# Edge products of the spline layer's first tiles made in the mean layer's edge stage and kept in HBM; spline messages summed in plain fp32

## The chip, the cores and the metric

The kernel runs on one core of one Trainium2 chip, in one launch. The metric is device time in microseconds (us), as the median of several runs. The engines of the core are TensorE (PE; PEld is its weight load), VectorE (DVE), ScalarE (ACT), GpSimd (POOL) and SyncE (SP), and 16 DMA engines that serve the queues of SyncE, ScalarE and GpSimd.

## The reference

Four graph layers over 2500 nodes of 256 features and 80000 edges sorted by destination. Each layer's output is added to x and normalised. Two layers matter here: the first (a mean of gathered rows) and the edge part of the second (spline).

```python
# layer 0 (mean)
sums = segment_sum(x[src], dst)
aggr = sums / maximum(counts, 1.0)[:, None]
out = aggr @ W_l.T + x @ W_r.T + b_r
...
# layer 1 (spline): edge_attr is 80000 x 384, e does not depend on x
e = edge_attr @ W_edge.T + b_edge
h = x @ W_node.T + b_node
msg = e * h[row]
agg = segment_sum(msg, col)
```

## The kernel before

The edges lie in 625 tiles of 128. A step of every edge stage handles a pair of tiles (G = 2) whose destinations fall in one window of 128 nodes. There are PAIRS = 332 steps, and every buffer of a step has R = 4 slots. The stages run one behind the other, each in its own block, with a barrier between them: setup, edges_mean, nodes_mean (with the layer norm and the projection to h_table), edges_spline, nodes_spline, the ball layer, the gate layer. In a block each engine runs its own list of instructions in the order written, and semaphores tie the lists. Nothing is scheduled by a planner.

**edges_mean.** For pair u ScalarE writes the two columns of source indices (set_indices, L345), once the sum of pair u-4 is done. GpSimd gathers 128 rows of x per tile (L354, two indirect DMAs a pair). VectorE makes the two one-hot matrices (L361). TensorE multiplies one-hot by rows into a PSUM bank (L417, two fp32 matmuls, two records each in the trace), and VectorE adds the bank to the node sums agg (L369), two pairs later. SyncE has nothing to do in this stage.

**edges_spline.** SyncE loads the pair's edge_attr (L659, 2 x 128 x 384 fp32, 384 KB), once the products of pair u-4 are done. TensorE multiplies it by W_edge (L732, six fp32 matmuls, twelve records). VectorE adds the bias (L695), makes the one-hots (L361) and multiplies by the gathered rows of h_table (L701). For the segment sum the message is split in two: ScalarE rounds it to fp32r (L674, high), VectorE subtracts that (L707, low), and TensorE sums both parts with four fp32r matmuls (L742), two pairs behind the products. VectorE adds to agg (L369) three pairs behind. Indices (L345) wait for the message of pair u-4, in the same ScalarE list as L674.

split_bias (L606) is a helper that the gate layer uses: it rounds a bias to a high and a low row for a matmul with a matrix of ones.

## Time and profile before

| | |
|---|---|
| median of 3 runs | 4867.71 us (4855.47 to 4880.73) |
| span of the profiled execution | 4857.2 us, 98590 instructions |
| PE busy, share of the span | 3901.8 us, 80% |
| DVE | 3321.0 us, 68% |
| POOL | 2645.6 us, 54% |
| ACT | 2048.2 us, 42% |
| DMA, mean | 131 GB/s |

The span runs from the first to the last instruction of one profiled execution. That execution's own time beside its span isn't listed apart from the three runs. Busy shares are means over stages of different kinds. The mean layer's edge stage lies from about 64 to 900 us of the span, the spline layer's from 1050 to 2088, the ball layer's from about 2350 to 3260, the gate layer's from about 3500 to 4760. Within a stage the steps repeat, so a few steps or one grouped view tell its pace. Busy time of PE is modelled, since matmuls are pipelined: records start closer together than they last.

### The profile page before, as it was taken

The numbers are of one execution on the slowest core, as the hardware profiler recorded it, in microseconds if no ns is written. First come the engines' busy times: TensorE is split into PE (matmuls) and PEld (weight loads), VectorE is DVE, ScalarE is ACT, GpSimd is POOL, SyncE is SP. The second block draws the span as 40 slices with busy tenths as digits, with TensorE's granted clock in tenths as the row PEclk, the third lists the DMA queues.
The fourth block names the chain that finished last, engine by engine and source line by source line (L and its number), as shares of the span: only waits on it lengthen the run. The fifth ranks groups of instructions, "written<-read, shape, count | busy, mean of one in ns | idle before, by whom it ended". The sixth has DMA issues, their size and how long they took to land. (4 is left out here: it accounts for less than half of the span.)

```text
span 4857.2 us, 98590 instructions
## 1 busy us (share of the span) xinstructions
PE 3901.8 (80%) x19650; PEld 3218.2 (66%) x19651; DVE 3321.0 (68%) x10349; ACT 2048.2 (42%) x6323; POOL 2645.6 (54%) x2771
## 2 busy tenths in 40 slices
PE   4777777669999999967466777762599999999993
PEld 2444444448888888856355555551299999999993
DVE  3333333348888888888577777776388888888887
ACT  0000000112222222255688888886155555555552
POOL 5777777326666666610566766650144444554441
PEclk6666666889999999989799999996799999999996
DMA  4333333137777777700333333330266655656652
GB/s 132 104 105 105 105 104 105 41 94 212 213 212 212 213 212 211 213 22 0 94 97 94 99 97 97 96 83 1 78 173 171 171 171 171 173 170 172 172 172 65
DMA packets 355292, 635.32 MB, mean 131 GB/s; under 512 B 59461, under 2 KB 245709, under 8 KB 355157
## 3 DMA queue, kind: packets, MB, share of 16 engines
q0 software_dynamic: 149696, 437.90, 34.2%
q1 hardware_dynamic: 205461, 196.23, 12.1%
q14 instruction: 124, 1.02, 0.1%
q8 instruction: 11, 0.18, 0.0%
HBM read 620.83 MB, written 13.06 MB: 131 GB/s over the span
## 5 line engine op out<-in xcount | busy, mean ns | idle before, releaser
L369 DVE TENSOR_TENSOR agg<-agg,l_seg 128x257 f32 (+1 forms) x1332 | 554.9, 417 | 684.9 <-PE l_seg L417 545.2
L354 POOL DMA_INDIRECT l_rows<-p_table,l_idx x664 | 631.2, 951 | 662.0 <-ACT l_idx L345 557.6
L732 PE MATMUL l_prod<-we,l_attr 128*128 128x256 f32 x3984 | 924.6, 382 | 15.3 <-DMA l_attr<-in_ea 15.3
L354 POOL DMA_INDIRECT l_rows<-h_table,l_idx x664 | 684.8, 1031 | 359.4 <-ACT l_idx L345 247.3
L354 POOL DMA_INDIRECT l_rows<-x_table,l_idx x672 | 636.8, 948 | 366.3 <-ACT l_idx L345 188.5
L732 PEld LDWEIGHTS l_prod<-we,l_attr 128*128 128x128 f32 x3984 | 733.8, 190 | 106.0 <-DMA l_attr<-in_ea 15.7
L417 PE MATMUL l_seg<-l_rows,l_hot 128*128 128x257 f32 x1328 | 611.6, 609 | 227.9 <-DMA l_rows<-in_x,l_idx 214.3
L354 POOL DMA_INDIRECT l_rows<-in_x,l_idx x664 | 629.6, 948 | 219.2 <-issue 195.9
L417 PEld LDWEIGHTS l_seg<-l_rows,l_hot 128*128 128x128 f32 x1328 | 354.0, 294 | 485.2 <-issue 250.8
L1627 PE MATMUL l_p_core<-w,l_hidT 128*128 128x256 f32 x2656 | 626.9, 379 | 0.0
L1196 PE MATMUL l_seg<-l_scaled,l_hot 128*128 128x257 f32 x1344 | 401.8, 424 | 266.4 <-ACT l_scaled L1018 206.5
L345 ACT ACTIVATE l_idx<-src_t 128x2 int32 (+1 forms) x1339 | 259.1, 194 | 772.7 <-PE l_seg L417 759.9
L1627 PEld LDWEIGHTS l_p_core<-w,l_hidT 128*128 128x128 f32 x2656 | 504.4, 190 | 65.6
L674 ACT ACTIVATE l_high<-l_msg 128x512 fp32r<-128x512 f32 x332 | 209.3, 631 | 794.5 <-DVE l_msg L701 794.5
L361 DVE TENSOR_SCALAR l_hot<-iota,rel_t 128x128 fp32r<-128x128 f32 (+1 forms) x1992 | 522.9, 324 | 2.0 <-PEq L1733 0.9
L1196 PEld LDWEIGHTS l_seg<-l_scaled,l_hot 128*128 128x128 f32 x1344 | 243.7, 201 | 349.1 <-ACT l_scaled L1018 322.6
L1548 ACT ACTIVATE l_gate<-l_gsum 128x512 f32<-128x512 f32 x332 | 209.9, 632 | 552.9 <-DVE l_gsum L1584 552.9
L1073 DVE CUSTOM_DVE_ANT_0 l_junk<-l_rows,l_base 128x256 f32<-128x256 f32 x672 | 279.7, 417 | 97.7 <-PE l_base L1189 76.4
L695 DVE TENSOR_TENSOR l_edge<-l_prod,l_bias 128x512 f32<-128x512 f32 x332 | 229.7, 692 | 165.6 <-PE l_prod L732 165.6
L1018 ACT ACTIVATE l_scaled<-l_rows,l_fsrc 128x256 f32<-128x256 f32 x672 | 301.4, 498 | 0.0
L1560 DVE TENSOR_TENSOR l_stack<-l_attr,l_stack 64x256 fp32r<-64x256 f32 x333 | 140.7, 423 | 197.8 <-ACT l_stack L1529 197.8
L1608 PE MATMUL l_p_hid<-ident,l_rows 128*128 128x128 f32 x1328 | 254.4, 273 | 26.2 <-DMA l_rows<-p_table,l_idx 26.2
(309 smaller groups left out, 8046.1 us busy)
## 6 DMA issues: line engine op xcount, KB each, us to landing
l_attr<-in_ea SPq DMA_DIRECT2D x332, 384.0 KB
l_attr<-in_ea SPq DMA_DIRECT2D x666, 64.0 KB, 2.9
l_rows<-x_table,l_idx POOLq DMA_INDIRECT x672, 2.8
l_rows<-in_x,l_idx POOLq DMA_INDIRECT x664
l_rows<-h_table,l_idx POOLq DMA_INDIRECT x664
l_rows<-p_table,l_idx POOLq DMA_INDIRECT x664
p_table<-n_made SPq DMA_DIRECT2D x1, 5120.0 KB, 14.5
x_table<-xs SPq DMA_DIRECT2D x1, 2570.0 KB
```

The lines of the kernel that those rows point to most:

```text
L345: nc.scalar.activation(idx[:, j, :], table_cols(k.src_t, u), ACT.Copy).then_inc(idx_set, 1)
L354: nc.gpsimd.indirect_dma_start(rows[:, j, e, :], None, table, bass.IndirectOffsetOnAxis(idx[:, j, e:e + 1], 0)).then_inc(gathered[j], 16)
L361: last = nc.vector.tensor_scalar(hot[:, j, e, :], k.iota[:, :], col(k.rel_t, u * G + e), None, ALU.is_equal)
L369: nc.vector.tensor_tensor(at(k.agg, w, width), at(k.agg, w, width), seg[:, 0:width], ALU.add).then_inc(added, 1)
L417: last = nc.tensor.matmul(seg[j][:, 0:AW], hot[:, j, e, :], rows[:, j, e, :], start=(e == 0), stop=(e == G - 1))
L695: nc.vector.tensor_tensor(edge[:, j % 2, :, :], prod[j][:, :, :], bias[:, :, :], ALU.add).then_inc(edge_in, 1)
L732: last = mm(prod[j][:, e, :], attr[:, j, e, c, :], k.we[:, c, :], start=(c == 0), stop=(c == KC1 - 1))
L1018: nc.scalar.activation(scaled[:, j % 2, e, 0:D], rows[:, j, e, 0:D], ACT.Copy, scale=fsrc[:, j // HB, j % HB, e:e + 1]).then_inc(scaled_in, 1)
L1073: V.tensor_tensor_reduce(out=junk[:, j % 2, e, :], in0=rows[:, j, e, 0:D], in1=base[j % 2][:, e, 0:D], scale=1.0, scalar=0.0, op0=ALU.mult ...
L1196: last = mm(seg[j % 2][:, 0:AW], hot[:, j, e, :], scaled[:, j % 2, e, :], start=(e == 0), stop=(e == G - 1))
L1608: mm(p_hid[b][:, c, e * P:(e + 1) * P], rows[:, j, e, f], k.ident[:, :], is_transpose=True, start=(e == 0), stop=False)
L1627: last = mm(p_core[b][:, e, :], hidT[:, b, c, e, :], k.w2[:, c, :], start=False, stop=(e == G - 1 and c == DC - 1))
```

## The change

The edge product of the first tile of each pair moves from edges_spline to edges_mean. There SyncE loads that tile's edge_attr (192 KB), TensorE multiplies it by W_edge ahead of the pair's own sum (three fp32 matmuls), VectorE adds the bias, and ScalarE, one pair later, stores the 128 x 256 result (128 KB) to a new HBM tensor e_table. In edges_spline SyncE loads the second tile's edge_attr and the pair's stored product. The second tile's bias comes in by a matmul with ones, so VectorE multiplies PSUM by the gathered row at once. The message isn't split any more: its sum is two plain fp32 matmuls, one pair behind the products, and the work of L674 and L707 is gone. PSUM has four banks for the products and four for the sums in both stages.

```diff
 def edges_mean
+            @block.sync
+            def _(sp):
+                for u, i, j in pairs(sp):
+                    wait(sp, multiplied, u + 1 - R)
+                    t = sp.value_load(k.tile_row[0:1, bass.DynSlice(u * G, 1)], min_val=0, max_val=T - G)
+                    sp.dma_start(attr[:, j, :, :], k.ea1[bass.DynSlice(t, 1), :, :, :].rearrange("g p c e -> p (g c) e")
+                                 ).then_inc(attr_in[j], 16)
...
             @block.scalar
             def _(act):
+                def store(u, j):
+                    act.wait_ge(made_in, u + 1)
+                    act.dma_start(k.e_table[bass.DynSlice(u, 1), :, :].rearrange("u p f -> p (u f)"), made[:, j, :]).then_inc(stored[j], 16)
+
                 for u, i, j in pairs(act):
                     wait(act, summed, u + 1 - R)
                     set_indices(nc, k, idx, u, j, idx_set)
+                    if reached(u, 1):
+                        store(u - 1, (j - 1) % R)
...
+                def biased(u, i, j):
+                    dve.wait_ge(multiplied, u + 1)
+                    wait(dve, stored[j], i * 16)
+                    nc.vector.tensor_tensor(made[:, j, :], prod[j][:, 0:D], k.be[:, :], ALU.add).then_inc(made_in, 1)
...
                     one_hots(nc, k, u, j, hot, hot_ready)
+                    biased(u, i, j)
...
             @block.tensor
                 for u, i, j in pairs(pe):
+                    pe.wait_ge(attr_in[j], i * 16 + 16)
+                    wait(pe, made_in, u + 1 - R)
+                    for c in range(KC1):
+                        last = nc.tensor.matmul(prod[j][:, 0:D], attr[:, j, c, :], k.we[:, c, :], start=(c == 0), stop=(c == KC1 - 1))
+                    last.then_inc(multiplied, 1)
                     wait(pe, added, u + 1 - R)
...
 def edges_spline
-                    sp.dma_start(attr[:, j, :, :, :], k.ea1[bass.DynSlice(t, G), :, :, :].rearrange("g p c e -> p g c e")
+                    sp.dma_start(attr[:, j, :, :], k.ea1[bass.DynSlice(t + 1, 1), :, :, :].rearrange("g p c e -> p (g c) e")
                                  ).then_inc(attr_in[j], 16)
+                    wait(sp, msg_ready, u + 1 - R)
+                    sp.dma_start(made[:, j, :], k.e_table[bass.DynSlice(u, 1), :, :].rearrange("u p f -> p (u f)")).then_inc(made_in[j], 16)
...
                 def message(u, i, j):
-                    dve.wait_ge(edge_in, u + 1)
                     dve.wait_ge(gathered[j], i * 16 * G + 16 * G)
-                    nc.vector.tensor_tensor(msg[:, j, :, :], edge[:, j % 2, :, :], rows[:, j, :, :], ALU.mult).then_inc(msg_ready, 1)
+                    dve.wait_ge(made_in[j], i * 16 + 16)
+                    wait(dve, summed, u + 1 - R)
+                    nc.vector.tensor_tensor(msg[:, j, 0, :], made[:, j, :], rows[:, j, 0, :], ALU.mult)
+                    dve.wait_ge(multiplied, u + 1)
+                    nc.vector.tensor_tensor(msg[:, j, 1, :], prod[j][:, 0:D], rows[:, j, 1, :], ALU.mult).then_inc(msg_ready, 1)
...
                 def products(u, i, j):
-                    for e in range(G):
-                        for c in range(KC1):
-                            last = mm(prod[j][:, e, :], attr[:, j, e, c, :], k.we[:, c, :], start=(c == 0), stop=(c == KC1 - 1))
+                    mm(prod[j][:, 0:D], k.ones_r[:, :], bias_hl[:, 0, :], start=True, stop=False)
+                    for c in range(KC1):
+                        last = mm(prod[j][:, 0:D], attr[:, j, c, :], k.we[:, c, :], start=False, stop=(c == KC1 - 1))
...
                 def segment(u, j):
-                    pe.wait_ge(low_in, u + 1)
-                    pe.wait_ge(high_in, u + 1)
+                    pe.wait_ge(msg_ready, u + 1)
...
-                        for n, part in enumerate((high, low)):
-                            last = mm(seg[j % 2][:, 0:D], hot[:, j, e, :], part[:, j % 2, e, :], start=(e == 0 and n == 0), stop=(e == G - 1 and n == 1))
+                        last = mm(seg[j][:, 0:D], hot[:, j, e, :], msg[:, j, e, :], start=(e == 0), stop=(e == G - 1))
```

Three places of the built order show it. The names of semaphores in brackets go by number, and a number is used again from stage to stage: in the rows of before `conv_ready` stands for the sum of the mean stage.

First, ScalarE's list inside the loop of the mean stage, before:

```order
L345 ISA [waits conv_ready]
L345 ACTIVATE l_idx<-src_t 128x2
L345 ISA [waits conv_ready]
L345 ACTIVATE l_idx<-src_t 128x2
L51 REGISTER_ALU
```

and now:

```order
L345 ISA [waits l0_summed]
L345 ACTIVATE l_idx<-src_t 128x2
L408 ISA [waits l0_made_in]
L408 DMA e_table<-l_made 128x256
L345 ISA [waits l0_summed]
L345 ACTIVATE l_idx<-src_t 128x2
L408 ISA [waits l0_made_in]
L408 DMA e_table<-l_made 128x256
L51 REGISTER_ALU
```

Between the indices of one pair and those of the next there now stand a wait for the biased product and the issue of its store.

Second, TensorE's list in the loop of the mean stage (l_prod is the edge product, l_seg the sum; the bracket of L451 names the one-hots and the gather), before:

```order
L414 REGISTER_ALU [waits turned]
L415 ISA [waits rows_in]
L417 MATMUL l_seg<-l_rows,l_hot 128x257 [waits setup_loaded]
L417 MATMUL l_seg<-l_rows,l_hot 128x257
L58 REGISTER_ALU
```

and now:

```order
L58 ISA [waits passed_ready]
L445 MATMUL l_prod<-we,l_attr 128x256 [waits l0_made_in]
L445 MATMUL l_prod<-we,l_attr 128x256 x2
L448 REGISTER_ALU [waits l0_added]
L449 ISA [waits l0_hot_ready]
L451 MATMUL l_seg<-l_rows,l_hot 128x257 [waits setup_loaded]
L451 MATMUL l_seg<-l_rows,l_hot 128x257
```

The three product matmuls of a pair stand ahead of its sum, and so behind the sum of the pair before.

Third, VectorE's list at the start of the spline stage, one and a half pairs, before:

```order
L695 TENSOR_TENSOR l_edge<-l_prod,l_bias 128x512 [waits n0_lturned]
L361 TENSOR_SCALAR l_hot<-iota,rel_t 128x128 x2
L701 TENSOR_TENSOR l_msg<-l_edge,l_rows 128x512 [waits xs_zero,n0_lcopied]
L707 TENSOR_TENSOR l_low<-l_msg,l_high 128x512 [waits n0_lmult,n0_ladded]
L695 TENSOR_TENSOR l_edge<-l_prod,l_bias 128x512 [waits n0_lturned]
```

and now:

```order
L361 TENSOR_SCALAR l_hot<-iota,rel_t 128x128 x2
L718 TENSOR_TENSOR l_msg<-l_made,l_rows 128x256 [waits setup_chain,iotas]
L720 TENSOR_TENSOR l_msg<-l_prod,l_rows 128x256 [waits l0_summed]
L361 TENSOR_SCALAR l_hot<-iota,rel_t 128x128 x2
L718 TENSOR_TENSOR l_msg<-l_made,l_rows 128x256 [waits l0_ones_set,passed_ready]
```

Three operations of 512 columns became two of 256, of which L718 alone reads both operands from SBUF.

## Rows read from the trace of the kernel before

**Rows 1.** The page, part 1: busy us, share of the span, instructions.
```profile
PE 3901.8 (80%) x19650; PEld 3218.2 (66%) x19651; DVE 3321.0 (68%) x10349; ACT 2048.2 (42%) x6323; POOL 2645.6 (54%) x2771
```

**Rows 2.** Table of stretches: busy us and count by engine, granted clock, DMA share, GB/s.
```profile
100.00:890.00 790.00, 581.49 (x1260) 336.23 (x1260) 277.33 (x945) 63.86 (x315) 597.71 (x632) 0.62 0.36 105
1100.00:2060.00 960.00, 960.00 (x4971) 845.55 (x4970) 814.81 (x1866) 225.12 (x622) 641.46 (x622) 1.00 0.76 212
2350.00:3250.00 900.00, 630.91 (x3254) 507.45 (x3253) 646.67 (x3907) 750.09 (x2926) 625.26 (x661) 0.94 0.36 98
```

**Rows 3.** Groups, 200 to 400 us: busy us, mean ns, idle before, releasers.
```profile
L354 POOL DMA_INDIRECT l_rows<-in_x,l_idx x161 | 152.7, 948 | 49.1 <-issue 47.8 <-ACT l_idx L345 1.2
```

**Rows 4.** Timeline of POOL and PE, mean stage: start us, us, count, idle before.
```profile
879.84 0.95 POOL L354 DMA_INDIRECT l_rows<-in_x,l_idx  x1 [0.30 <-issue]
...
893.61 0.94 POOL L354 DMA_INDIRECT l_rows<-in_x,l_idx  x1 [0.30 <-issue]
894.86 0.94 POOL L354 DMA_INDIRECT l_rows<-in_x,l_idx  x1 [0.30 <-issue]
...
897.73 2.05 PE L417 MATMUL l_seg<-l_rows,l_hot 128*128 128x257 f32 x4 [0.44 <-DMA l_rows<-in_x,l_idx]
```

**Rows 5.** Groups of the spline stage, 1100 to 2060 us.
```profile
L732 PE MATMUL l_prod<-we,l_attr 128*128 128x256 f32 x3730 | 863.4, 381 | 0.0
...
L354 POOL DMA_INDIRECT l_rows<-h_table,l_idx x622 | 641.7, 1032 | 319.3 <-ACT l_idx L345 215.8 <-issue 103.4
L695 DVE TENSOR_TENSOR l_edge<-l_prod,l_bias 128x512 f32<-128x512 f32 x311 | 215.1, 692 | 145.6 <-PE l_prod L732 145.6
```

**Rows 6.** Timeline, end of the projection and start of the spline stage.
```profile
1039.29 0.42 DVE L571 TENSOR_TENSOR n_made<-n_lprod,bn 128x256 f32 x1 [1.40 <-PE n_lprod L596]
1039.74 0.38 SPq L602 DMA_DIRECT2D h_table<-n_made  x1
...
1062.29 0.19 ACT L345 ACTIVATE l_idx<-src_t 128x2 int32<-128x2 int32 x1
1062.84 0.69 DVE L695 TENSOR_TENSOR l_edge<-l_prod,l_bias 128x512 f32<-128x512 f32 x1 [1.12 <-PE l_prod L732]
1063.26 0.95 POOL L354 DMA_INDIRECT l_rows<-h_table,l_idx  x1 [5.29 <-ACT l_idx L345]
```

**Rows 7.** Timeline, VectorE, last pair of the spline stage.
```profile
2082.25 0.69 DVE L695 TENSOR_TENSOR l_edge<-l_prod,l_bias 128x512 f32<-128x512 f32 x1 [0.45 <-PE l_prod L732]
```

**Rows 8.** Timeline, inside the spline stage.
```profile
1400.36 0.68 DVE L701 TENSOR_TENSOR l_msg<-l_edge,l_rows 128x512 f32<-128x512 f32 x1
1400.39 1.47 POOL L354 DMA_INDIRECT l_rows<-h_table,l_idx  x1 [0.30 <-issue]
1400.96 0.68 DVE L707 TENSOR_TENSOR l_low<-l_msg,l_high 128x512 fp32r<-128x512 f32 x1
...
1402.17 0.95 POOL L354 DMA_INDIRECT l_rows<-h_table,l_idx  x1 [0.31 <-ACT l_idx L345]
...
1402.71 2.83 PE L732 MATMUL l_prod<-we,l_attr 128*128 128x256 f32 x12
...
1405.22 0.44 PE L742 MATMUL l_seg<-l_high,l_hot 128*128 128x256 f32 x1
...
1405.59 0.69 DVE L695 TENSOR_TENSOR l_edge<-l_prod,l_bias 128x512 f32<-128x512 f32 x1 [0.51 <-PE l_prod L732]
```

**Rows 9.** Timeline, mean stage at the full clock.
```profile
78.23 1.14 PE L417 MATMUL l_seg<-l_rows,l_hot 128*128 128x257 f32 x4 [0.61 <-DMA l_rows<-in_x,l_idx]
...
79.51 0.20 ACT L345 ACTIVATE l_idx<-src_t 128x2 int32 x1 [1.54 <-PE l_seg L417]
```

**Rows 10.** DMA queues, 100 to 900 and 1100 to 2000 us: packets, MB, engines' share.
```profile
q0 software_dynamic: 30551, 83.44, 36.2%
...
q0 software_dynamic: 27962, 76.40, 40.5%
q1 hardware_dynamic: 79297, 114.65, 35.8%
```

More of the change, by code:

```diff
@@ L396, in _ @@
                     set_indices(nc, k, idx, u, j, idx_set)
+                    if reached(u, 1):
+                        store(u - 1, (j - 1) % R)
+                store(PAIRS - 1, R - 1)
+                for j in range(R):
+                    act.wait_ge(stored[j], 16 * (PAIRS // R))
             @block.vector
@@ L668, in _ @@
             def _(act):
-                AHEAD = 2
-                def split_high(u, j):
-                    act.wait_ge(msg_ready, u + 1)
-                    wait(act, summed, u - 1)
-                    nc.scalar.activation(high[:, j % 2, :, :], msg[:, j, :, :], ACT.Copy).then_inc(high_in, 1)
                 for u, i, j in pairs(act):
@@ L678, in _ @@
                     set_indices(nc, k, idx, u, j, idx_set)
-                    if reached(u, AHEAD):
-                        split_high(u - AHEAD, (j - AHEAD) % R)
-                for u in range(PAIRS - AHEAD, PAIRS):
-                    split_high(u, u % R)
             @block.vector
             def _(dve):
-                there = Windows(k, dve, 3)
-                for e in range(G):
-                    last = nc.vector.tensor_copy(bias[:, e, :], k.be[:, :])
-                last.then_inc(bias_set, 1)
@@ L691, in _ @@
-                dve.wait_ge(bias_set, 1)
-                def biased(u, j):
-                    dve.wait_ge(multiplied, u + 1)
-                    nc.vector.tensor_tensor(edge[:, j % 2, :, :], prod[j][:, :, :], bias[:, :, :], ALU.add).then_inc(edge_in, 1)
-                def message(u, i, j):
-                    dve.wait_ge(edge_in, u + 1)
-                    dve.wait_ge(gathered[j], i * 16 * G + 16 * G)
-                    nc.vector.tensor_tensor(msg[:, j, :, :], edge[:, j % 2, :, :], rows[:, j, :, :], ALU.mult).then_inc(msg_ready, 1)
@@ L703, in split_low, with message @@
-                def split_low(u, j):
-                    dve.wait_ge(high_in, u + 1)
-                    wait(dve, summed, u - 1)
-                    dve.wait_ge(msg_ready, u + 1)
-                    nc.vector.tensor_tensor(low[:, j % 2, :, :], msg[:, j, :, :], high[:, j % 2, :, :].bitcast(FP32), ALU.subtract
-                                            ).then_inc(low_in, 1)
+                there = Windows(k, dve, 2)
+                def message(u, i, j):
+                    dve.wait_ge(gathered[j], i * 16 * G + 16 * G)
+                    dve.wait_ge(made_in[j], i * 16 + 16)
+                    wait(dve, summed, u + 1 - R)
+                    nc.vector.tensor_tensor(msg[:, j, 0, :], made[:, j, :], rows[:, j, 0, :], ALU.mult)
+                    dve.wait_ge(multiplied, u + 1)
+                    nc.vector.tensor_tensor(msg[:, j, 1, :], prod[j][:, 0:D], rows[:, j, 1, :], ALU.mult).then_inc(msg_ready, 1)
@@ L710, in _ @@
                 for u, i, j in pairs(dve):
-                    biased(u, j)
                     one_hots(nc, k, u, j, hot, hot_ready)
                     message(u, i, j)
-                    if reached(u, 1):
-                        split_low(u - 1, (j - 1) % R)
-                    if reached(u, 3):
-                        accumulate(nc, k, dve, u - 3, there(u, j), seg[(j - 3) % 2], D, summed, added)
-                split_low(PAIRS - 1, R - 1)
-                for u in range(PAIRS - 3, PAIRS):
-                    accumulate(nc, k, dve, u, there(u + 3, 0), seg[u % 2], D, summed, added)
+                    if reached(u, 2):
+                        accumulate(nc, k, dve, u - 2, there(u, j), seg[(j - 2) % R], D, summed, added)
@@ L723, in _ @@
+                for u in range(PAIRS - 2, PAIRS):
+                    accumulate(nc, k, dve, u, there(u + 2, 0), seg[u % R], D, summed, added)
             @block.tensor
@@ L1734, in phase @@
             live.clear()
+        k.e_table = nc.dram_tensor("e_table", (PAIRS, P, D), FP32).ap()
         k.h = nc.dram_tensor("h_table", (W * P, D), FP32).ap()
```

39 lines of the change are left out of this document (21 added, 18 removed).

## The prediction

> **What bounds the kernel now.** The page comes first [rows 1]: PE is busy 80% of the span and POOL 54%, which says nothing of a single stage. So the second view is the table of stretches [rows 2]. In the mean layer's edge stage PE is busy 581.49 of 790 us at a granted clock of 0.62 (a mix of the levels 1.2 and 2.4 GHz), in the spline layer's edge stage all 960 us at 1.00. Third, the groups of each stage, to see what each engine waits for. In the mean stage POOL's gathers (948 ns each) wait for "issue" alone, but for 1.2 us of 200 [rows 3]: POOL, issuing back to back, sets the pace. From 879.84 to 894.86 twelve gathers take 15.02 us, so a pair of tiles (two gathers) takes 2.503 us, twice 0.95 + 0.30 [rows 4]. In the spline stage the products L732 wait for nothing, while POOL waits 215.8 us for its indices and VectorE 145.6 us for the products [rows 5]: TensorE sets the pace. The biased product L695 of the second pair starts at 1062.84 and that of the last at 2082.25 [rows 6, 7]: 330 steps of 3.089 us. Each loop runs 332 pairs.
>
> **Spline stage, TensorE.** A pair has 12 product records, two for each fp32 matmul. Twelve start between 1402.71 and 1405.22: 0.209 us a record at the full clock [rows 8]. The four fp32r matmuls fill the rest of 3.089 us, 0.58 or 0.145 each. The change leaves 6 product records, 4 of the two plain fp32 sums (as many columns, so 0.209 too) and one fp32r matmul for the bias: 10 x 0.209 + 0.145 = 2.24 us. That is below POOL's 2.503, so POOL becomes the bound.
>
> **Spline stage, the others.** VectorE is busy 814.81 of 960 us [rows 2], 2.62 us a pair. L695 (0.69), L701 and L707 (0.68 each) go [rows 5, 8]; two products of 128x256 come, 0.42 each by L571's addition of that shape [rows 6]: 1.41 us a pair. ScalarE's L674 goes. An index waits for the message of four pairs back, about 6.6 us of links (the same as in the ring below, without TensorE) against 4 x 2.5 = 10. Of SyncE's loads 128 KB of e_table come and 192 KB of edge_attr go: 320 KB a pair for 384, with the gathers 576 KB (589,824 bytes), which in 2.55 us are 231 GB/s for 212 now [rows 2]; the four slots cover loads that come later.
>
> **Spline stage, POOL.** Its gathers average 1032 ns here against 948 [rows 3, 5]. The one at 1400.39 takes 1.47 us and ends 0.22 us after L707; the one at 1402.17, with no such operation beside it, takes 0.95 [rows 8]. L701 and L707 read two operands from SBUF each; after the change one operation does, and the time under such operations falls from 1.36 to 0.42 us. Bounds: 2.503 a pair if the delay goes wholly, 2.503 + 2 x 0.084 = 2.67 if it stays. I take 2.55, nearer the lower end for that fall. Starts and ends of the stage are taken as equal (shorter first products against the new split of the bias). 332 x (3.089 - 2.55) = **-179 us** (-195 to -139). The Trainium skill, SBUF — State Buffer, "Who interferes with whom", says that a VectorE instruction with two SBUF inputs contends with a GpSimd instruction that reads SBUF, and that issue order decides who blocks. By that rule alone most of the delay would go with L707 and the sum would be nearer -195; by the mean of the rows, kept as it is, -139. By that rule, the trace agrees in where the long gather ends.
>
> **Mean stage: a new ring.** Before, an index waits only for the sum of four pairs back. Now ScalarE's queue reads: index u+1, wait for the biased product u, store u, index u+2. So index u+2 stands behind store u, that behind VectorE's addition u, that behind TensorE's product u, that behind the sum of pair u-1, and that waits for gather u-1 to land. Three pairs can't take less than this chain:
> - two gathers, 893.61 to 895.80: 2.19; from there to TensorE's start at 897.73: 1.93 [rows 4]
> - 4 sum and 6 product records at the full clock: 10 x 0.209 + 0.32 of pipeline (2.83 for twelve, less 12 x 0.209) = 2.41; to VectorE 0.05 (1405.54 to 1405.59) [rows 8]
> - the addition 0.42; the issue of a DMA behind it 0.03 + 0.38 (L602 behind L571) [rows 6]
> - ScalarE's next start 0.14 and the index 0.20 (79.37, where the sum ends, to 79.51) [rows 9]
> - index to gather 0.78 (1062.48 to 1063.26) [rows 6].
> Together 8.53 us with the DMA queues otherwise empty. They won't be: 192 KB of edge_attr come in and 128 KB go out per pair. The gathers' packets hold the DMA engines for 36.2% of 2.503 = 0.91 us a pair in the mean stage, and for 40.5% of 3.089 = 1.25 in the spline stage, beside SyncE's 384 KB [rows 10]: 0.17 us more for each gather, the lower bound of the delay. The upper is to stand behind both bursts: 35.8% of 3.089 is 1.106 us for 384 KB, so 0.55 + 0.37 = 0.92. I take 0.55, the middle: by the links' times the second gather's packets and the next pair's bursts start at about the same moment. No row shows ScalarE issuing a DMA; I price it as SyncE's. The Trainium skill, DMA: Bandwidth & Descriptors, "Queues, rings and completion order", says that a DMA engine drains a whole packet of one ring before it turns to the next. By that rule a gather can stand behind one burst of each of the two queues, and the sum would be +217; by the nearest row it would be +134.
>
> 8.53 + 0.55 = 9.08, a third is **3.03 us** a pair for 2.503 (2.90 and 3.15 by the bounds). 332 x 0.527 = 175, and 2 at the start, where the third pair's gather waits for the first product: **+177 us** (+134 to +217). SyncE's load and TensorE's own 2.09 us a pair lie beside this chain and cost nothing while it is longer. If the ring weren't there they would still fit under POOL's 2.503.
>
> **Clock.** TensorE would be busy 2.41 of 3.03 us, 80%. That lies between the mean stage of now (74%, clock 0.62) and the spline's (100%, 1.00); the ball stage has 70% and 0.94 [rows 2]. At 1.2 GHz the ten records alone would take 4.2 us, longer than the chain, so TensorE would never idle, and where it never idles the clock is 1.00. I add 5 us for stretches at the lower level.
>
> **Sum.** 4857.2 (the span; what lies around it isn't listed) + 177 - 179 + 5 = 4860. The median of the runs, 4867.7, lies 10.5 above that span, so 4871: no change. Within 0.5% (24 us) a measurement can't tell from none.
>
> **Rivals.**
> - **The chain is as short as its rows**: gathers land almost unhindered (2.90 us) and POOL runs at 2.503 in the spline stage: +134 - 195 + 5 = -56, 4812. For it: bursts half as long as the spline stage's. Against: three queues on the same engines. Chance 0.22.
> - **Gathers pay in full**, slower: they stand behind both bursts in the mean stage (3.15 us) and keep 1032 ns in the spline stage: +217 - 139 + 5 = +83, 4951. It decides from some 3.1 us a pair in the mean stage on. For it: the 1.47 us gather, and a store to HBM per pair, for which no row exists. 0.20.
> - **The clock falls** for long in the mean stage: 4.2 us a pair is 332 x 1.17 = +388 on the forecast; for a quarter of the stage +97, 4968. The clock paragraph speaks against it. 0.08.
> - **The ring doesn't bind** and the mean stage keeps 2.503: 4868 - 179 = 4689. It would need the store out of the indices' way; the order of ScalarE's rows speaks against. 0.05.
> - **The forecast**: both effects cancel within some 45 us, 4826 to 4916. 0.45.
>
> **How the numbers follow.** Faster by over 0.5%: 0.22 + 0.05 + 0.07 of the forecast's case = 0.34. Slower: 0.20 + 0.08 + 0.11 = 0.39. Within: 0.27. The range takes in the forecast and most of the first three rivals: 4795 to 4980.
>
> **What would show it.** In the mean stage: pairs of gathers 3.03 us apart, POOL waiting for L345 and L345 following the store, PE waiting for DMA some 0.6 us a pair, clock over 0.95. In the spline stage: POOL waiting for issue alone, gathers near 950 ns, PE idle about 0.3 us a pair, 2.55 us for all. POOL without waits in the mean stage, or a PE that still never idles in the spline stage, would break the forecast.

## The result, and the profile after

The changed kernel takes **4980.74 us** (median of 4 runs, 4959.60 to 5002.16), the kernel before 4870.32 (median of 4, 4855.47 to 4880.73). The ratio is **1.0237, with a 95% interval of 1.0202 to 1.0271**: slower by over 0.5%, and just outside the range of the forecast (to 4980). The profiled execution took 4959.60 us, with a span of 4957.8. It is the fastest of the four, 21 us below their median, and all stages of the changed kernel below are read from it.

First the ends of the two changed stages: each begins with POOL's first gather (L354) and ends with the last addition to the sums (L369). Timeline of POOL and VectorE, before (start us, us, engine, line, operation, idle before):

```profile
64.14 0.95 POOL L354 DMA_INDIRECT l_rows<-in_x,l_idx  x1 [17.15 <-ACT l_idx L345]
...
900.01 0.42 DVE L369 TENSOR_TENSOR agg<-agg,l_seg 128x257 f32 x1 [2.07 <-PE l_seg L417]
...
1050.74 0.98 POOL L354 DMA_INDIRECT l_rows<-h_table,l_idx  x1 [16.27 <-ACT l_idx L345]
...
2087.36 0.42 DVE L369 TENSOR_TENSOR agg<-agg,l_seg 128x256 f32 x1 [0.48 <-DVE agg L369]
```

The same view, after:

```profile
62.05 0.94 POOL L354 DMA_INDIRECT l_rows<-in_x,l_idx  x1 [17.14 <-ACT l_idx L345]
...
1185.11 0.42 DVE L369 TENSOR_TENSOR agg<-agg,l_seg 128x257 f32 x1 [0.49 <-DVE agg L369]
...
1333.04 0.98 POOL L354 DMA_INDIRECT l_rows<-h_table,l_idx  x1 [17.64 <-ACT l_idx L345]
...
2188.76 0.42 DVE L369 TENSOR_TENSOR agg<-agg,l_seg 128x256 f32 x1 [0.49 <-DVE agg L369]
```

| | before | after | difference | forecast |
|---|---|---|---|---|
| mean layer's edge stage | 836.3 | 1123.5 | **+287** | +177, and 5 for the clock |
| spline layer's edge stage | 1037.0 | 856.1 | **-181** | -179 |
| ball stage | 942.0 | 947.5 | +5 | 0 |
| all the rest of the span | 2041.9 | 2030.7 | -11 | 0 |
| span | 4857.2 | 4957.8 | +101 | +3 |

So the spline stage came out as forecast, and the mean stage took 105 us more than forecast. The table of stretches, after (us, then busy us and count for PE, PEld, DVE, ACT and POOL, then granted clock, DMA share, GB/s); it answers to [rows 2]:

```profile
100.00:890.00 790.00, 596.15 (x2329) 470.46 (x2328) 284.65 (x928) 47.17 (x232) 440.11 (x465) 0.92 0.58 174
300.00:350.00 50.00, 37.12 (x127) 29.53 (x126) 16.38 (x55) 2.64 (x13) 24.58 (x26) 0.80 0.51 149
700.00:850.00 150.00, 112.99 (x479) 87.39 (x478) 57.99 (x189) 9.56 (x47) 89.80 (x96) 1.00 0.63 188
1400.00:1800.00 400.00, 382.80 (x1715) 302.82 (x1715) 237.79 (x779) 31.71 (x156) 304.97 (x313) 1.00 0.80 230
```

The mean stage has no one pace. POOL's count is two gathers a pair: in 700:850, at clock 1.00, 96 gathers are 48 pairs, 3.12 us each; in 300:350, at 0.80, 26 gathers are 13 pairs, 3.85 us each. Over the whole stage, from the first gather of the first pair to that of the last, a pair takes 3.37 us. The spline stage is at 1.00, and PE now idles 17 of 400 us.

Who waits for whom in the mean stage (groups of after, 100 to 1100 us, answering to [rows 3]: busy us, mean ns, idle before, releasers):

```profile
L354 POOL DMA_INDIRECT l_rows<-in_x,l_idx x591 | 559.4, 947 | 441.3 <-ACT l_idx L345 293.4 <-issue 148.0
L445 PE MATMUL l_prod<-we,l_attr 128*128 128x256 f32 x1776 | 473.4, 407 | 0.0
...
L451 PE MATMUL l_seg<-l_rows,l_hot 128*128 128x257 f32 x1182 | 352.9, 425 | 243.0 <-DMA l_rows<-in_x,l_idx 234.2 <-DVE l_hot L361 8.1
...
L345 ACT ACTIVATE l_idx<-src_t 128x2 int32 x296 | 60.2, 203 | 941.9 <-DVE l_made L428 493.3 <-PE l_seg L451 448.6
```

Before, POOL waited for "issue" alone. Now the ring shows in three rows: POOL waits 293.4 us for the index (L345), the index for the biased product (L428) through the store queued ahead of it, and PE 234.2 us for the gathers. The 448.6 us that the view puts down to L451 are the same wait: the sum that an index itself needs is that of four pairs back, which is done before its chain's own sum begins. The gathers themselves are as short as before (947 ns). The spline stage's gathers, groups of after, 1400 to 1800 us, answering to [rows 5]:

```profile
L354 POOL DMA_INDIRECT l_rows<-h_table,l_idx x313 | 306.5, 979 | 95.3 <-issue 84.7 <-ACT l_idx L345 10.7
```

1032 ns became 979, and POOL waits for little but issue: it sets the pace there, as forecast. What is left of the delay shows in the order of starts (timeline of after; L718 reads both operands from SBUF):

```profile
1604.47 0.94 POOL L354 DMA_INDIRECT l_rows<-h_table,l_idx  x1 [0.30 <-issue]
1604.51 0.43 DVE L718 TENSOR_TENSOR l_msg<-l_made,l_rows 128x256 f32<-128x256 f32 x1 [1.39 <-DMA l_rows<-h_table,l_idx]
...
1653.12 0.43 DVE L718 TENSOR_TENSOR l_msg<-l_made,l_rows 128x256 f32<-128x256 f32 x1 [1.39 <-DMA l_rows<-h_table,l_idx]
1653.18 1.19 POOL L354 DMA_INDIRECT l_rows<-h_table,l_idx  x1 [0.30 <-issue]
```

The gather that starts just ahead of L718 takes 0.94 us, the one that starts just behind it 1.19. Over 1400 to 1800 us, 105 gathers start while L718 runs and take 1.045 us on average; the other 207 take 0.946.

One turn of the ring at the full clock, timeline of after (the gathers of a pair, its sum, the next pair's product and bias, the store, the index, the gather of three pairs on):

```profile
723.06 0.95 POOL L354 DMA_INDIRECT l_rows<-in_x,l_idx  x1 [1.79 <-ACT l_idx L345]
...
724.31 0.95 POOL L354 DMA_INDIRECT l_rows<-in_x,l_idx  x1 [0.30 <-issue]
...
727.77 1.11 PE L451 MATMUL l_seg<-l_rows,l_hot 128*128 128x257 f32 x4 [1.78 <-DMA l_rows<-in_x,l_idx]
...
728.72 1.46 PE L445 MATMUL l_prod<-we,l_attr 128*128 128x256 f32 x6
...
730.31 0.42 DVE L428 TENSOR_TENSOR l_made<-l_prod,be 128x256 f32<-128x256 f32 x1 [3.00 <-PE l_prod L445]
...
730.90 0.34 ACTq L408 DMA_DIRECT2D e_table<-l_made  x1
...
731.39 0.20 ACT L345 ACTIVATE l_idx<-src_t 128x2 int32 x1 [4.00 <-DVE l_made L428]
...
732.40 0.95 POOL L354 DMA_INDIRECT l_rows<-in_x,l_idx  x1 [1.46 <-ACT l_idx L345]
```

Its links are 2.20 + 2.51 + 2.54 + 1.08 + 1.01 = 9.34 us for three pairs. And a turn in which the clock was low, the same view:

```profile
500.33 0.94 POOL L354 DMA_INDIRECT l_rows<-in_x,l_idx  x1 [3.48 <-ACT l_idx L345]
...
501.58 0.96 POOL L354 DMA_INDIRECT l_rows<-in_x,l_idx  x1 [0.30 <-issue]
...
505.31 2.08 PE L451 MATMUL l_seg<-l_rows,l_hot 128*128 128x257 f32 x4 [2.73 <-DMA l_rows<-in_x,l_idx]
...
507.18 2.22 PE L445 MATMUL l_prod<-we,l_attr 128*128 128x256 f32 x6
...
509.24 1.03 PE L451 MATMUL l_seg<-l_rows,l_hot 128*128 128x257 f32 x4
509.44 0.42 DVE L428 TENSOR_TENSOR l_made<-l_prod,be 128x256 f32<-128x256 f32 x1 [4.83 <-PE l_prod L445]
...
510.51 0.20 ACT L345 ACTIVATE l_idx<-src_t 128x2 int32 x1 [6.52 <-PE l_seg L451]
...
511.53 0.94 POOL L354 DMA_INDIRECT l_rows<-in_x,l_idx  x1 [3.99 <-ACT l_idx L345]
```

TensorE stood still for 2.73 us, and the four sum records behind that took 2.08 us where the same four take 1.03 at 509.24: the lower level, 1.2 GHz. The six product records took 2.22 for 1.46, the clock rising in their midst. From the sum's start to the bias it is 4.13 us for 2.54 above, and the turn takes 11.20 us.

### The profile page after: what moved, and what is told of

Read it like the earlier page. It is cut to its first block and busy times, and to the rows that moved or that the text cites. A ratio compares the mean times of both kernels' runs of the same rounds, so it can differ in the third digit from the quotient of the medians.

```text
span 4957.8 us, 103558 instructions
## 1 busy us (share of the span) xinstructions
PE 3924.4 (79%) x19982; PEld 3271.6 (66%) x19983; DVE 3073.1 (62%) x10349; ACT 1876.3 (38%) x5994; POOL 2601.9 (52%) x2771
## 3 DMA queue, kind: packets, MB, share of 16 engines
q14 instruction: 124, 1.02, 0.1%
## 5 line engine op out<-in xcount | busy, mean ns | idle before, releaser
L354 POOL DMA_INDIRECT l_rows<-p_table,l_idx x664 | 629.8, 948 | 663.1 <-ACT l_idx L345 558.9
L345 ACT ACTIVATE l_idx<-src_t 128x2 int32 (+1 forms) x1339 | 264.3, 198 | 1828.8 <-DVE l_msg L720 778.7
L354 POOL DMA_INDIRECT l_rows<-in_x,l_idx x664 | 628.4, 946 | 507.5 <-ACT l_idx L345 340.8
L354 POOL DMA_INDIRECT l_rows<-x_table,l_idx x672 | 635.0, 945 | 373.5 <-ACT l_idx L345 191.9
L354 POOL DMA_INDIRECT l_rows<-h_table,l_idx x664 | 649.4, 978 | 219.6 <-issue 180.1
L369 DVE TENSOR_TENSOR agg<-agg,l_seg 128x257 f32 (+1 forms) x1332 | 555.7, 417 | 221.3 <-issue 172.5
L451 PE MATMUL l_seg<-l_rows,l_hot 128*128 128x257 f32 x1328 | 395.4, 424 | 272.9 <-DMA l_rows<-in_x,l_idx 264.1
L428 DVE TENSOR_TENSOR l_made<-l_prod,be 128x256 f32<-128x256 f32 x332 | 140.9, 424 | 660.5 <-PE l_prod L445 660.3
L445 PE MATMUL l_prod<-we,l_attr 128*128 128x256 f32 x1992 | 530.6, 406 | 4.9 <-DMA l_attr<-in_ea 4.9
L451 PEld LDWEIGHTS l_seg<-l_rows,l_hot 128*128 128x128 f32 x1328 | 256.6, 206 | 384.0 <-issue 158.0
L361 DVE TENSOR_SCALAR l_hot<-iota,rel_t 128x128 f32<-128x128 f32 (+1 forms) x1992 | 501.9, 303 | 2.3 <-PEq L1738 0.9
L740 PE MATMUL l_prod<-we,l_attr 128*128 128x256 f32 x1992 | 485.2, 380 | 0.0
L445 PEld LDWEIGHTS l_prod<-we,l_attr 128*128 128x128 f32 x1992 | 411.7, 207 | 73.5 <-DMA l_attr<-in_ea 5.3
L748 PE MATMUL l_seg<-l_msg,l_hot 128*128 128x256 f32 x1328 | 367.7, 399 | 36.3 <-DVE l_msg L720 32.3
L740 PEld LDWEIGHTS l_prod<-we,l_attr 128*128 128x128 f32 x1992 | 355.2, 190 | 43.2
L718 DVE TENSOR_TENSOR l_msg<-l_made,l_rows 128x256 f32<-128x256 f32 x332 | 142.6, 430 | 314.4 <-DMA l_rows<-h_table,l_idx 313.3
```

Source lines behind the costliest of these rows:

```text
L345: nc.scalar.activation(idx[:, j, :], table_cols(k.src_t, u), ACT.Copy).then_inc(idx_set, 1)
L354: nc.gpsimd.indirect_dma_start(rows[:, j, e, :], None, table, bass.IndirectOffsetOnAxis(idx[:, j, e:e + 1], 0)).then_inc(gathered[j], 16)
L361: last = nc.vector.tensor_scalar(hot[:, j, e, :], k.iota[:, :], col(k.rel_t, u * G + e), None, ALU.is_equal)
L369: nc.vector.tensor_tensor(at(k.agg, w, width), at(k.agg, w, width), seg[:, 0:width], ALU.add).then_inc(added, 1)
L445: last = nc.tensor.matmul(prod[j][:, 0:D], attr[:, j, c, :], k.we[:, c, :], start=(c == 0), stop=(c == KC1 - 1))
L451: last = nc.tensor.matmul(seg[j][:, 0:AW], hot[:, j, e, :], rows[:, j, e, :], start=(e == 0), stop=(e == G - 1))
```

## The experiments

The theory was: (A) a ring of three pairs through ScalarE's queue sets the mean stage's time, and (B) TensorE's low clock lengthens its turns. The rivals were that the traffic of the store and the load is the bound, that the store's place on ScalarE is at fault by itself, and that the spline stage's gain comes from the plain sums and not from the moved product. A mean stage's pace below is from its first pair's first gather to its last pair's; where only one run was made, its difference from another single run has no interval, and the stages of its trace carry the verdict. (A "ring" is a closed chain of waits: each of its steps waits for the one before it, and the first for the last of some pairs earlier.)

**The store two pairs late** (a ring of four pairs):

```diff
                     set_indices(nc, k, idx, u, j, idx_set)
-                    if reached(u, 1):
-                        store(u - 1, (j - 1) % R)
+                    if reached(u, 2):
+                        store(u - 2, (j - 2) % R)
+                store(PAIRS - 2, R - 2)
                 store(PAIRS - 1, R - 1)
```

> The changed kernel with one edit: in the mean stage ScalarE stores the product of two pairs back, not of one, so index u+2 stands behind store u-1. Theory 1 (a ring of three pairs through ScalarE's store sets the mean stage): the ring now spans four pairs, 9.5 us of links over four is 2.4 us, under GpSimd's 2.5. The mean stage falls from 1123 us to about 850 (2.5 to 2.6 us a pair), POOL waits for nothing, and the kernel takes about 4690 us. Theory 2 (the added DMA traffic, 320 KB a pair, slows the gathers whatever the order): nothing changes, about 4960 to 5000 us. Theory 3 (TensorE's clock): the clock stays near 0.92 and so does the time.

4690.43 us (4 runs), ratio to the kernel before 0.9629 (0.9610 to 0.9648). The mean stage took 852.7 us, 2.554 a pair, with the same work, the same engines and the same traffic as the changed kernel. Stretches of this kernel:

```profile
100.00:850.00 750.00, 685.14 (x2944) 539.59 (x2943) 366.55 (x1178) 59.82 (x295) 556.60 (x590) 1.00 0.78 232
```

The clock is 1.00 and 232 GB/s flow, where the changed kernel had 174: the added work was never the bound.

**Filler matmuls**: TensorE does more, to keep its clock; the ring stays.

```diff
                     wait(pe, added, u + 1 - R)
+                    for c in range(2):
+                        nc.tensor.matmul(seg[j][:, 0:D], k.ident[:, :], k.we[:, c, :], start=True, stop=True)
                     pe.wait_ge(hot_ready, u + 1)
```

> The changed kernel with two more fp32 matmuls of 128x256 a pair on TensorE in the mean stage, behind the product and ahead of the sum's wait, on data that nobody uses (their bank is overwritten by the sum). They fill TensorE's idle time, 0.84 us a pair. Theory 1 with the clock as its second part: granted clock 1.00, the ring at its full-clock length of 9.5 us, 3.15 us a pair, mean stage about 1050 us for 1123, kernel about 4890 us. Theory 2 (traffic) or a ring that doesn't care for the clock: more work on TensorE can only cost, 1123 us or more.

4920.37 us. The mean stage took 1066.0 us, 57 less than the changed kernel's 1123.5, though two fp32 matmuls a pair were added. Its stretches, and its indices' group (100 to 850 us):

```profile
100.00:850.00 750.00, 735.68 (x3284) 611.06 (x3282) 296.00 (x937) 47.60 (x234) 443.46 (x470) 1.00 0.61 185
```

```profile
L354 POOL DMA_INDIRECT l_rows<-in_x,l_idx x470 | 444.1, 945 | 307.8 <-ACT l_idx L345 205.0 <-issue 102.8
```

The clock is 1.00 throughout, a pair takes 3.20 us, and POOL still waits 205 us for indices. So (B) is shown as a part of its own, about 57 us or somewhat more, and (A) as the larger: 230 of the 287 us stay with the clock at its full level. The 230 are not the ring's alone, though: with the fillers TensorE is busy 735.68 of 750 us, so part of them can be the fillers' own cost. The kernel took 4920.37 us where about 4890 was expected; 19 us of that lie in the spline layer's node stage, which this change doesn't touch (see the product one pair ahead).

**The store taken away**: stores only for the first three pairs, and the spline stage loads these three again and again; ScalarE still waits for the biased product.

```diff
                     act.wait_ge(made_in, u + 1)
-                    act.dma_start(k.e_table[bass.DynSlice(u, 1), :, :].rearrange("u p f -> p (u f)"), made[:, j, :]).then_inc(stored[j], 16)
+                    if isinstance(u, int) and u < R - 1:
+                        act.dma_start(k.e_table[bass.DynSlice(u, 1), :, :].rearrange("u p f -> p (u f)"), made[:, j, :]).then_inc(stored[j], 16)
```

> The changed kernel without the stores to HBM, but for the first three pairs; ScalarE still waits for each biased product ahead of the next index, and the spline stage loads those three stored products again and again (so most products of first tiles are wrong; the spline stage's traffic is the same). Theory 1: the ring stays and loses the issue (0.4 us) and what the write adds to the gathers' landing (0.1 to 0.4): about 9.4 of 10.1 us, 3.1 us a pair, mean stage 1030 to 1050 us. Theory 2 (traffic): without 128 of 320 KB the stage falls most of the way to 836 us.

**The load taken away**: the mean stage's edge_attr only for its first four pairs.

```diff
-                for u, i, j in pairs(sp):
-                    wait(sp, multiplied, u + 1 - R)
-                    t = sp.value_load(k.tile_row[0:1, bass.DynSlice(u * G, 1)], min_val=0, max_val=T - G)
-                    sp.dma_start(attr[:, j, :, :], k.ea1[bass.DynSlice(t, 1), :, :, :].rearrange("g p c e -> p (g c) e")
+                for j in range(R):
+                    sp.dma_start(attr[:, j, :, :], k.ea1[bass.DynSlice(j, 1), :, :, :].rearrange("g p c e -> p (g c) e")
```

> The changed kernel with SyncE loading the mean stage's edge_attr for the first four pairs only; TensorE multiplies these four tiles again and again (the stored products are wrong beyond them). Theory 1: the ring stays and loses only what the load adds to the gathers' landing, 0.2 to 0.5 us of 10.1: 3.2 to 3.3 us a pair, mean stage about 1080 us. Theory 2 (traffic): without 192 of 320 KB the stage falls most of the way to 836 us.

Without the store 4837.00 us and a mean stage of 983.7 (2.95 a pair); without the load 4864.93 and 1008.8 (3.03). Stretches of the one, then of the other:

```profile
100.00:850.00 750.00, 602.36 (x2547) 470.12 (x2546) 313.87 (x1020) 51.86 (x255) 481.09 (x510) 0.99 0.54 156
```

```profile
100.00:850.00 750.00, 602.03 (x2490) 455.37 (x2490) 310.88 (x993) 50.45 (x248) 470.38 (x498) 1.00 0.44 131
```

The ring is there in both, at 2.95 and 3.03 us for 2.50: their stages are still 147 and 172 us longer than before the change, with less traffic than in the store two late. Both gained more than was expected (983.7 us for 1030 to 1050, and 1008.8 for about 1080), since the clock came back as well. Each transfer does lengthen the turn. Against the changed kernel's turns at full clock (3.17 us a pair, below), three pairs gain 0.42 us without the load; without the store it is 0.66, of which 0.34 is the issue on ScalarE. In both the clock was 0.99 to 1.00, so most of part (B) was gone too. How TensorE waited for the gathers, 100 to 850 us, in the changed kernel, without the load, and in the kernel before (us in total, times, longest us):

```profile
PE l_seg L451 <- DMA l_rows<-in_x,l_idx: 176.1, 110, 3.9
...
PE l_seg L449 <- DMA l_rows<-in_x,l_idx: 149.1, 237, 2.4
...
PE l_seg L417 <- DMA l_rows<-in_x,l_idx: 185.7, 290, 1.5
```

The changed kernel waits seldom and long, the one without the load often and briefly, at 0.92 and 1.00. But the kernel before waits more briefly still, at 0.62, so the length of single waits isn't all that the clock follows. There TensorE had only the sum's four records a pair. Which idling brings the low level these runs don't tell.

**The store ahead of the index** (a ring of two pairs), only the order of two calls changed:

```diff
+                    if reached(u, 1):
+                        store(u - 1, (j - 1) % R)
                     wait(act, summed, u + 1 - R)
                     set_indices(nc, k, idx, u, j, idx_set)
-                    if reached(u, 1):
-                        store(u - 1, (j - 1) % R)
```

> The changed kernel with ScalarE's store of product u-1 put ahead of index u, not behind it: index u now stands behind store u-1, so the ring spans two pairs. The same instructions and bytes. Theory 1 (ring): 9.5 us of links over two pairs is 4.75 us a pair at the full clock; TensorE then idles about half the time, its clock falls as in the mean stage of before, and its 2.4 us in the ring become up to 4.5: 4.75 to 5.8 us a pair, mean stage 1580 to 1930 us, kernel 5420 to 5770 us. Theory 2 (traffic, or TensorE's load): the order of two instructions on an idle engine changes nothing, 4960 to 5000 us.

5646.44 us; the mean stage took 1808.8, 5.44 a pair. Its stretches and the group of its gathers:

```profile
100.00:850.00 750.00, 442.71 (x1365) 344.53 (x1366) 166.20 (x544) 27.65 (x136) 257.05 (x273) 0.81 0.36 107
```

```profile
L354 POOL DMA_INDIRECT l_rows<-in_x,l_idx x273 | 257.9, 945 | 490.9 <-ACT l_idx L345 419.4 <-issue 71.4
```

Two pairs share a turn of 10.9 us, in which PE is busy 59% and the clock is 0.81.

**TensorE's product one pair ahead** of the sum (the removed lines are the body of `sums`), ScalarE's order as in the changed kernel:

```diff
                     last.then_inc(multiplied, 1)
-                    wait(pe, added, u + 1 - R)
-                    pe.wait_ge(hot_ready, u + 1)
-                    pe.wait_ge(gathered[j], i * 16 * G + 16 * G)
-                    for e in range(G):
-                        last = nc.tensor.matmul(seg[j][:, 0:AW], hot[:, j, e, :], rows[:, j, e, :], start=(e == 0), stop=(e == G - 1))
-                    last.then_inc(summed, 1)
+                    if reached(u, 1):
+                        sums(u - 1, (j - 1) % R, (i if j == 0 else i + 1) * 16 * G)
+                sums(PAIRS - 1, R - 1, (PAIRS // R) * 16 * G)
```

> The changed kernel with ScalarE's order as it is, but TensorE's list in the mean stage turned: product u+1 stands ahead of sum u, not behind it. So the product that store u waits for stands behind the sum of pair u-2, and the ring spans four pairs. Theory 1 (ring through ScalarE's store and TensorE's list): as with the store two pairs late, about 2.55 us a pair, mean stage 850 us, kernel about 4690 us. If the store's place on ScalarE's queue alone were the fault (its wait or its issue, whatever it waits for), it stays at 4960 to 5000 us.

4710.81 us; mean stage 847.8, 2.543 a pair, clock 1.00. The store stands where it stood, and the loss is gone: what costs time is the closed chain, not the store's place or its engine. The product no longer stands behind the previous pair's sum, so the ring has a fourth pair in it. Its whole run is 20 us above that of the store two late, though its mean stage is 5 shorter: 4 us of that lie in the spline stage (858.2 for 854.5), and 18 in the spline layer's node stage, between the spline and the ball stage, whose code is the same in both. This stretch in the store two late, then in this run:

```profile
1920.00:2174.00 254.00, 152.89 (x680) 127.24 (x680) 201.22 (x214) 143.62 (x271) 12.10 (x21) 0.84 0.04 11
```

```profile
1919.00:2191.00 272.00, 174.01 (x680) 144.06 (x680) 201.42 (x214) 142.64 (x270) 18.29 (x20) 0.76 0.04 10
```

The same 680 records ran at a clock of 0.76 instead of 0.84. The filler run and those without the store or the load have the longer stretch too, and so has the profiled execution of the store three late (4688.75 us, where that kernel's other three took 4666.64 to 4671.63). So some 18 us come and go from one execution to the next, and single whole times can't be compared more closely than that.

**The plain sums alone**: the kernel before, with only the split of the messages removed.

```diff
-                        for n, part in enumerate((high, low)):
-                            last = mm(seg[j % 2][:, 0:D], hot[:, j, e, :], part[:, j % 2, e, :], start=(e == 0 and n == 0), stop=(e == G - 1 and n == 1))
+                        last = mm(seg[j % 2][:, 0:D], hot[:, j, e, :], msg[:, j, e, :], start=(e == 0), stop=(e == G - 1))
```

> The kernel before with the spline stage's split taken out alone: the message is summed by two plain fp32 matmuls, the products stay where they were. Theory 1 (TensorE bounds the stage of before): 12 + 4 fp32 records of 0.209 us are 3.34 us a pair for 3.09; the stage grows by some 85 us from 1037, kernel about 4950 us, though VectorE loses 0.68 us a pair and ScalarE its rounding. Rival (the split's hand-offs over ScalarE and VectorE bound the stage): it falls below 1037 us.

4980.67 us beside 4865.84: the spline stage grew to 1155.8 us (+119; 3.44 a pair). Expected were 3.34 and some 85 us, from 0.209 us a record; in this trace the product records start 0.216 us apart, and 16 of that make 3.45. Groups of that kernel, 1400 to 1800 us:

```profile
L354 POOL DMA_INDIRECT l_rows<-h_table,l_idx x232 | 219.6, 947 | 180.9 <-ACT l_idx L345 145.0 <-issue 36.0
...
L692 DVE TENSOR_TENSOR l_msg<-l_edge,l_rows 128x512 f32<-128x512 f32 x116 | 79.3, 684 | 0.0
```

Here the gathers are back at 947 ns, though L692 reads both operands from SBUF: in this stage only 2 of 231 gathers start while it runs.

**The split kept**: the store two late, with the split of the messages put back into the spline stage.

```diff
+                def split_low(u, j):
+                    dve.wait_ge(high_in, u + 1)
+                    wait(dve, summed, u - 1)
+                    nc.vector.tensor_tensor(low[:, j % 2, :, :], msg[:, j, :, :], high[:, j % 2, :, :].bitcast(FP32), ALU.subtract
+                                            ).then_inc(low_in, 1)
...
-                    pe.wait_ge(msg_ready, u + 1)
+                    pe.wait_ge(low_in, u + 1)
+                    pe.wait_ge(high_in, u + 1)
```

> The kernel with the store two pairs late, and the split put back into its spline stage (high and low parts, four fp32r matmuls, two pairs behind; the rounding on ScalarE, the subtraction on VectorE). It isolates what the plain sums give once the product is moved. TensorE has 6 x 0.209 + 5 x 0.145 = 1.98 us a pair, so GpSimd bounds the stage in both. If VectorE's operations with two operands from SBUF hold up the gathers (here 0.68 + 0.42 us a pair, against 0.42), they take about 1.03 us on average and the stage 2.6 to 2.67 us a pair, 10 to 35 us more than 854, kernel 4700 to 4725 us. If they don't matter, 4690 us.

4708.85 us; the spline stage took 871.1 for 854.5 (2.605 a pair for 2.561). Stretches and gathers of this kernel:

```profile
1400.00:1800.00 400.00, 331.54 (x1690) 255.31 (x1688) 324.25 (x922) 111.35 (x308) 303.41 (x309) 1.00 0.79 227
```

```profile
L354 POOL DMA_INDIRECT l_rows<-h_table,l_idx x309 | 305.1, 987 | 96.9 <-issue 67.2 <-ACT l_idx L345 29.7
L730 DVE TENSOR_TENSOR l_low<-l_msg,l_high 128x512 fp32r<-128x512 f32 x154 | 104.8, 681 | 0.0
```

The two together split the spline stage's gain: nearly all of it is the moved product. On TensorE, which was the bound before, plain sums are dearer; once the product has left, TensorE has room (331.54 of 400 with the split, some 383 in the store two late, which has none), POOL is the bound, and the plain sums are worth some 17 us, a difference of two single runs.

**The store three pairs late** (five pairs in the ring), and **both** cures together (two late, product ahead):

```diff
-                    if reached(u, 1):
-                        store(u - 1, (j - 1) % R)
+                    if reached(u, 3):
+                        store(u - 3, (j - 3) % R)
```

> The changed kernel with the store three pairs late. The ring through the store spans five pairs (9.5 us over five is 1.9), so nothing of it is left; the index still waits for the sum of four pairs back. If the 2.55 us a pair of the version two pairs late, against GpSimd's 2.503, are the rest of the ring of four, the mean stage falls by 10 to 15 us and the kernel takes about 4675 to 4680 us. If they are the gathers' own delay by traffic, it stays at 4690 us. A store this late could also make VectorE wait for its slot, then above 4690.

> The changed kernel with both cures: the store two pairs late and the product a pair ahead of the sum. The ring through the store spans five pairs as well. Expected as the store three pairs late: 4675 to 4690 us, with the same two readings.

4671.14 us (4 runs), ratio 0.9606 (0.9584 to 0.9627), and 4671.28 us, ratio 0.9621 (0.9589 to 0.9653): no difference between them. The mean stage is back at 2.503 us a pair in both, as before the change. Stretches and gathers of the store three late:

```profile
100.00:850.00 750.00, 700.83 (x2998) 547.49 (x2996) 372.74 (x1198) 61.09 (x300) 567.09 (x601) 1.00 0.80 236
```

```profile
L354 POOL DMA_INDIRECT l_rows<-in_x,l_idx x601 | 568.9, 947 | 183.2 <-issue 171.3 <-ACT l_idx L345 11.9
```

All traffic of the change is in it (236 GB/s), and POOL waits for issue again. This is the better version: 4% below the kernel before, and 6% below the changed kernel by the medians (4671.14 / 4980.74).

| ring in pairs | kernel | mean stage, us a pair | clock, 100 to 850 (changed: 890) |
|---|---|---|---|
| 2 | store ahead of the index | 5.44 | 0.81 |
| 3 | the changed kernel | 3.37 | 0.92 |
| 4 | store two late / product ahead | 2.55 / 2.54 | 1.00 |
| 5 | store three late | 2.50 (POOL's own) | 1.00 |

## Why the prediction was wrong, by its own steps

- **Spline stage: right in its time and its bound.** -181 us for -179; 2.566 us a pair for 2.55; gathers of 979 ns, of which two with their 0.30 us pauses make 2.56. That DMA would go at 231 GB/s is borne out by 230. TensorE idles less than was said, 17 of 400 us or 0.11 a pair for 0.3; its records start 0.216 us apart for the 0.209 that the sum took. That gathers were delayed by VectorE's operations with two SBUF operands is borne out, if one asks which of the two started first. In the changed kernel the 105 gathers that start under L718 take 1.045 us and the other 207 take 0.946; in the kernel before 128 start under L701 or L707 and take 1.118, the other 132 take 0.948. With the plain sums alone almost none starts under L692, and there is no delay. By the rule cited from the Trainium skill, SBUF — State Buffer, "Who interferes with whom", issue order decides who blocks, and for the gathers the trace agrees. In the other order VectorE loses next to nothing: L718 takes 0.43 us where a gather started just before it (1604.51). So 2.55 was right for its reason, but its size, a value chosen between two bounds, wasn't worked out: it needs the share of gathers that start under such an operation.
- **Mean stage, the ring: right in kind.** Three pairs in one closed chain, with POOL waiting for L345 and L345 following the store, is what the rows show, and rings of two, four and five pairs move the time as such a chain must. The rival without a ring (4689) came true only where the ring was lengthened.
- **The ring's length: too short by 0.43 us a turn.** Turns of the changed kernel in which no record ran at the low level (186 of 325) average 9.51 us, 3.17 a pair, for 9.08 and 3.03; that is 332 x 0.14 = 46 us. The mean links, with the forecast's in brackets: two gathers 2.24 (2.19), from there to the sum 2.51 (1.93 + 0.55 = 2.48), TensorE 2.46 (2.46), bias to index 1.17 (0.97), the rest 1.15 (0.98). So the miss lies mostly on ScalarE and behind it. The store's issue began 0.17 us behind the addition instead of 0.03 and took 0.34 for 0.38; the index began 0.24 behind it for 0.14; and in some turns POOL was still busy with earlier gathers (the rest is 1.02 at the median). The landing was priced well: the last packet of a pair's gathers lands 1.81 us behind the second gather's end in the kernel before and 2.26 in the changed one, 0.45 more for the 0.55 taken. By the rule cited from the Trainium skill, DMA: Bandwidth & Descriptors, "Queues, rings and completion order", a gather can stand behind one burst of each queue, for which the prediction had 0.92: one turn in ten has 0.90 or more (2.71 us), the mean only half of it.
- **The clock, and TensorE's work at no cost beside the chain: this step failed.** It said that at the lower level ten records take 4.2 us, longer than a third of the chain, so that TensorE would never idle and the clock would come back, at a cost of 5 us. Measured: 0.92 over the stage, and 0.20 us a pair beyond the full clock's 3.17, or 332 x 0.20 = 66 us; the filler run, in which TensorE keeps the clock, is 57 us shorter. Over all 325 turns (10.12 us) TensorE's own link takes 2.67 us for 2.46, and 0.58 pass from the landing to the sum's start for 0.12 in the kernel before: in 148 turns TensorE was still busy with earlier records when the gather had landed. The fault is that an average was used where the idling comes in bunches: three pairs follow one another at 2.5 us (gathers at 500.33, 502.85 and 505.34), then all wait (to 511.53). In such a bunch TensorE idles some 2.7 us, the next records run at 1.2 GHz, what follows in the bunch queues behind them, and the gap comes back. Such stretches change with calmer ones (700 to 850 us at 1.00).
- **Sum.** 46 + 66, less the 5 foreseen for the clock, are 107 us; the mean stage missed by 105. The median is 110 us above the forecast's 4871: 98 of that are in the span of the profiled execution, and its stages don't tell the other 12. Ball stage and the rest, taken as unchanged, moved by +5 and -11. The rival "the clock falls", for a quarter of the stage (4968), was nearest in its number and names the larger part of the cause, at a chance of 0.08; but the clock was low for 15% of the stage, and 46 us came from the ring's links. "Gathers pay in full" (4951) has 3.15 us a pair for the 3.17 at full clock by luck, since their landing was delayed by half of what it says, and it was wrong for the spline stage.
- **The test signs.** POOL waiting for L345, PE waiting for DMA: PE waited 234.2 us for L451's gathers over 296 pairs, 0.79 us a pair for 0.6. The signs that broke are the clock, 0.92 for over 0.95, and the pairs, 3.37 us apart for 3.03.

The four executions of the changed kernel scatter more (43 us) than those of before (25), and their times follow the granted clock of the whole span: 0.933, 0.931, 0.925 and 0.923 for 4959.60, 4964.00, 4997.48 and 5002.16 us.

## What to carry to other kernels

Where a wait for a late result is put into an in-order queue that also releases the pipeline's first step, write out the closed chain and count how many pairs are in it: its length over that number is a floor on the pace, and one more pair in the ring (here a store moved by one or two iterations, two lines) was worth more (271 and 288 us) than what the change gains in the spline stage (181). Taking away the store or the load that lengthens the chain gained about half of that or less (140 and 115 us), and some 66 us of each is the clock that came back. And TensorE's clock is not to be taken from its mean busy share (it was 0.62 at 74%, 0.94 at 70%, 0.92 at 75% and 1.00 at 80%): if the forecast leaves waits of some us on TensorE, look how they are spaced, and price the turns behind a wait at the lower level too.

## What the runs showed of the hardware that was not expected

- **More work on TensorE, less time**: two added fp32 matmuls a pair raised the granted clock from 0.92 to 1.00 and took 57 us off the stage. Waits of 2.73 us before a burst stood ahead of records at 1.2 GHz (four in 2.08 us for 1.03), while the many short waits without the load (none above 2.4 us, PE busy 602 of 750) left the clock at 1.00. In the kernel before, waits of at most 1.5 us went with 0.62.
- **Three queues at once** (gathers, 192 KB in, 128 KB out a pair) ran at 236 GB/s in the store three late, with gathers still 947 ns on POOL; what they lengthen is the landing. From the second gather's end to the pair's last packet it is 1.81 us in the kernel before, 1.97 with stores alone, 2.10 with loads alone, 2.26 in the changed kernel and 2.62 in the store three late.
- **A store's issue on ScalarE** took 0.34 us of its queue (L408), near the 0.38 of SyncE's in [rows 6] that stood in for it; the index started 0.14 us behind it at the median and 0.24 in the mean.
- **Gathers of the same size** took 947, 979, 987 and 1032 ns in the four spline stages, and the traffic (190, 230, 227 and 212 GB/s) doesn't order them. What does it in the main is who starts first: gathers that start while VectorE runs an operation with two SBUF operands take 1.045 us (L718, 256 columns) to 1.118 (L701 and L707, 512 columns each, back to back), all others 0.946 to 0.950. Under the split kept's L730 and L737 149 of 308 start and take 1.027.
